# Leaving out the dummy matmuls that TensorE runs during the layer norms of a two-layer attention and expert kernel

### What does this kernel compute?

```python
def reference(x, ctx_512, ...):
    # layer 0: self attention (16 heads of 32) + MLP, then cross attention over the context + MLP
    x = x + _L0_xattn_ref(_layernorm(x), ctx_512, ...)
    # layer 0: h = x + norm(x) @ attn_w; 8 experts of width 512, silu(g) * u, top 2
    x = x + _L0_ffn_ref(_layernorm(x), ...)
    # layer 1: cross attention, 16 heads of 64
    x = x + _L1_xattn_ref(_layernorm(x), ctx_512, ...)
    # layer 1: self attention (16 heads of 8), norm, 8 experts, relu, top 2, norm
    x = x + _L1_ffn_ref(_layernorm(x), ...)
    return x

def _ln(x, g, b):
    m = jnp.mean(x, -1, keepdims=True)
    v = jnp.var(x, -1, keepdims=True)
    return (x - m) * jax.lax.rsqrt(v + 1e-05) * g + b
```

### Which lines change?

`keep_warm`, its constants and its calls are taken out: 2 dummies ahead of the first MLP, 3 ahead of layer 0's queries, 4 ahead of the second MLP, 6 and 4 ahead of the two norms of layer 0's experts, 6 ahead of layer 1's queries, and 3 and 5 in layer 1's last block. Nothing else is changed.

```diff
-            WARM_MLP = (2, 4)
-            WARM_QUERIES = (3, 6)
-            WARM_MOE = (6, 4)
-            WARM_L1 = (3, 5)
-
-            def keep_warm(n):
-
-
-                for _ in range(n):
-                    pe.matmul(PS[:, 0, 0:TOK], ident[0:TP, :], rows[:, :, :].rearrange("p r c -> p (r c)")[:, 0:TOK],
-                              start=True, stop=True)
-
-            def to_fm(src, idle=0):
-
-                keep_warm(idle)
+            def to_fm(src):
                 for t in range(TILES):
                     pe.wait_ge(tm_ready, tm.up())
                     ins = pe.transpose(PS[:, 7, t * TP:(t + 1) * TP], src[:, t, :], ident[0:TP, 0:TP])
...
-            def mlp(w, idle):
-                to_fm(hat, idle)
+            def mlp(w):
+                to_fm(hat)
...
-            mlp(w_a1, WARM_MLP[0])
+            mlp(w_a1)
...
-            to_fm(hat, WARM_QUERIES[0])
+            to_fm(hat)
...
-            mlp(w_a2, WARM_MLP[1])
-
-            to_fm(hat, WARM_MOE[0])
+            mlp(w_a2)
+
+            to_fm(hat)
...
-            to_fm(hat, WARM_MOE[1])
+            to_fm(hat)
...
-            to_fm(hat, WARM_QUERIES[1])
+            to_fm(hat)
...
-            to_fm(ta, WARM_L1[0])
+            to_fm(ta)
...
-            to_fm(tb, WARM_L1[1])
+            to_fm(tb)
```

More of the change, by code:

```diff
@@ L1856, in _ @@
             pe.wait_ge(consts_step, CONSTS)
-            to_fm(hat, 0)
+            to_fm(hat)
             pe.wait_ge(fm_ready, fm.up())
```

### What did one profiled run look like?

The page is one execution under the profiler, slowest core; times in us unless marked ns, Lnnn a source line. Parts: engine busy times, 40 slices in busy tenths (PEclk is TensorE's granted clock), DMA queues, the critical chain, the costliest instruction groups (busy, mean ns, idle before and its releaser), DMA issues.

```text
span 804.3 us, 12511 instructions
## 1 busy us (share of the span) xinstructions
PE 710.3 (88%) x4712; PEld 449.4 (56%) x4712; DVE 458.8 (57%) x1120; ACT 335.4 (42%) x500; POOL 287.0 (36%) x196
## 2 busy tenths in 40 slices
PE   1876799999999997889998999999999978687993
PEld 1563345555555544469984566555655535365883
DVE  7879875666655603576544855666566123547224
ACT  1643365555555462232214745444444532332330
POOL 4224360222210000203213888887788860001110
PEclk9998759999999997989999999999999998757997
DMA  9502000000000002102231000011100001000120
GB/s 240 113 1 63 1 1 1 13 2 13 13 13 13 13 13 79 52 1 79 80 78 38 21 21 13 21 32 32 33 2 13 13 13 53 0 2 26 56 75 11
DMA packets 24039, 27.30 MB, mean 34 GB/s; under 512 B 9010, under 2 KB 15642, under 8 KB 23986
## 3 DMA queue, kind: packets, MB, share of 16 engines
q1 hardware_dynamic: 23986, 26.59, 11.9%
HBM read 26.13 MB, written 0.28 MB: 33 GB/s over the span
## 4 chain that ended last, share of the span: by engine, by line
PE 69%; DVE 23%; ACT 3%; issue 3%; POOL 1%; DMA 1%; SPq 0%; DVEq 0%; ACTq 0%
PE PS L1695 18%; PE PS L1675 16%; PE PS L1645 8%; PE PS L1833 7%; PE PS L1818 7%; DVE mx L1146 4%; PE PS L1435 2%; DVE outs L1171 2%; PE PS L1427 2%; PE PS L1498 1%; DVE cst L1269 1%; PE PS L1707 1%; DVE Kblk L1035 1%; DVE hat L984 1%; PE PS L1790 1%
## 5 line engine op out<-in xcount | busy, mean ns | idle before, releaser
L1146 DVE TENSOR_REDUCE mx<-PS 128x1 f32<-128x500 f32 (+2 forms) x352 | 212.2, 649 | 110.9 <-PE PS L1645 109.6
L839 ACT ACTIVATE P<-PS 125x896 f32<-125x896 f32 x192 | 171.0, 917 | 176.8 <-PE PS L1675 162.8
L1645 PE MATMUL PS<-Kh,Qh 64*128 64x500 f32 (+1 forms) x448 | 129.1, 384 | 5.4 <-DVE mx L1146 2.4
L637 POOL TENSOR_TENSOR sums<-sums,P 125x896 f32<-125x896 f32 x48 | 101.3, 2110 | 35.7 <-ACT P L839 33.9
L1645 PEld LDWEIGHTS PS<-Kh,Qh 64*128 64x128 f32 x448 | 69.8, 193 | 77.0 <-issue 41.5
L667 POOL TENSOR_TENSOR wl<-we,wh 128x1024 fp32r<-128x1024 f32 (+1 forms) x16 | 30.0, 1883 | 220.1 <-DVE wh L1241 220.1
L1675 PE MATMUL PS<-Ql,Kh 64*125 64x448 f32 x384 | 99.5, 403 | 0.0
L1675 PE MATMUL PS<-Qh,Kh 64*125 64x448 f32 x384 | 83.2, 369 | 0.0
L1695 PE MATMUL PS<-P,craw 125*64 125x448 f32 x384 | 82.8, 552 | 0.0
L1695 PE MATMUL PS<-P,XX 125*64 125x448 f32 x384 | 82.6, 552 | 0.0
L1675 PE MATMUL PS<-Qh,Kl 64*125 64x448 f32 x384 | 77.6, 373 | 0.4 <-DMA Qh<-negT 0.4
(11 more groups left out here) (227 smaller groups left out, 969.1 us busy)
## 6 DMA issues: line engine op xcount, KB each, us to landing
we<-in_W SPq DMA_DIRECT2D x16, 256.0 KB, 2.6
rden<-inverses SPq DMA_DIRECT2D x28, 112.0 KB, 2.8
Y<-in_ctxT SPq DMA_DIRECT2D x8, 375.0 KB, 3.0
we<-in_gp SPq DMA_DIRECT2D x8, 256.0 KB, 2.7
we<-in_up SPq DMA_DIRECT2D x8, 256.0 KB, 3.3
we<-in_dp SPq DMA_DIRECT2D x8, 256.0 KB, 2.7
craw<-in_ctx SPq DMA_DIRECT2D x1, 2016.0 KB
wA<-in_a_li SPq DMA_DIRECT2D x3, 256.0 KB, 17.9
```

Of the source, the lines that this page charges most:

```text
L637: pool.tensor_tensor(sums[:, m % 2], sums[:, m % 2], P[:, 1, :, t, :], ALU.add).then_inc(pair_added, 1)
L839: sc.activation(P[:, n % 2, h2, :, :], PS[0:KP, 2 * h2:2 * h2 + 2, 0:HALF], ACT.Exp, scale=scale) \
L1146: v.tensor_reduce(dst, src, AX.X, ALU.max).then_inc(max_read[t], 1)
L1645: ins = pe.matmul(PS[:, max_bank(b, m, t), k * n:(k + 1) * n], q[:, r * 128:(r + 1) * 128], Kh[64 * t:64 * t + 64, b % 3, o:o + n], start= ...
```

### What were the times without the change?

| | before |
|---|---|
| time, median of 3 runs (lowest to highest) | 809.51 us (808.73 to 809.74) |
| the profiled execution's own time | 806.02 us |
| its span in the trace | 804.3 us |
| mean granted TensorE clock | 0.929 |
| TensorE matmuls, busy | 710.3 us (88%) x4712 |
| VectorE, busy | 458.8 us (57%) x1120 |
| ScalarE, busy | 335.4 us (42%) x500 |
| GpSimd, busy | 287.0 us (36%) x196 |

### What happened to the run time?

Run time went up by 1.0%.

| | before | after |
|---|---|---|
| time, median of 20 runs each (lowest to highest) | 808.59 us (800.48 to 812.68) | 814.58 us (810.47 to 820.98) |
| the profiled execution's own time | 806.02 us | 812.48 us |
| its span | 804.3 us | 810.7 us |
| mean granted TensorE clock | 0.929 | 0.905 |

The ratio is 1.0102, with an interval from 1.0079 to 1.0125: the kernel is slower by 1.0%, which is 8.2 us of 808.6. The medians of the table are only 6.0 us apart (0.7%), and the two profiled executions 6.4 us. So the direction is clear, and the size is 6 to 8 us.

A forecast was written before the change was run, and what follows sets the result against it. The prediction took TensorE to bound the kernel nearly everywhere, except during the eight norms, where VectorE sets the end. It summed 809.5 + 4.9 (transposes) + 1.8 (layer 1's queries) + 1 (expert layers) = 817 us, range 811.5 to 823 us.

The forecast's parts named there:

- The dummies are off the chain: At the norms: each group of dummies ends before its norm does, so taking them out directly gains about 0 us.
- The transposes run at half and lose 0.6 us at each of eight norms, 4.9 us: At all eight norms: the four transposes go from 1.09 to 1.7 us, all of it on the chain.
- The factor of 1.56: Linear matmuls, 0.61 us each at layer 0's queries against 0.39 us at layer 1's, taken as low against full clock.
- Layer 1's queries have a full clock to lose, 1.8 us: Behind layer 1's queries' norm: if half of the sixteen linear matmuls run at 0.61 us each, 1.8 us more.
- The expert layers lose 1 us, since VectorE's gate covers most of it: Gate and first expert products of the two expert layers: an estimated 1 us more, most being covered by VectorE's gate.
- Behind the other norms there is little left to lose: Matmuls behind most norms already run at the low clock, the same 4.9 us recurring, so little is lost there.

### Why was the prediction right in sign and size, and wrong in its largest term?

**The main cause.** With the dummies gone TensorE idles for 3.6 to 6.5 us at a norm, and behind most norms it then starts at 1.2 GHz instead of 2.4 GHz. That costs time above all at four of the eight norms, those of the two expert layers and of layer 1's queries. With the dummies left out at these four alone the kernel took 811.63 us, against 807.12 us of the kernel before run beside it (ratio 1.0064, interval 1.0033 to 1.0095), of the 1.0102 that leaving out all of them costs. Where the time goes is seen by setting the start of each of VectorE's 1120 instructions against its start in the profiled execution of before. The time in us that a stretch took more than there, in seven kernels that differ in their dummies only:

| stretch, by its place before | dummies there left out or tiny | dummies there kept |
|---|---|---|
| 340 to 356 us, norms of layer 0's experts | 1.26, 1.25, 1.25, 1.24 | -0.02, -0.02, 0.69 |
| 426 to 451 us, layer 1's queries | 1.73, 1.73, 1.76 | 0.00, 0.00, 0.00, 0.00 |
| 727 to 737 us, norm and gate of layer 1's experts | 0.37, 0.37, 0.36, 0.37 | 0.02, 0.02, -0.01 |
| 737 to 751 us, the experts' start behind it | 1.44, 1.44, -0.15, -0.15 | 1.12, 1.09, -0.11 |

So 1.25, 1.73 and 0.37 us go with the missing dummies, some 3.4 us together. The one exception, 0.69 us, is an execution whose clock was low at the gate's products though the dummies were there. The last row does not go with them: it is large or small with and without dummies, as the low stretches fall there.

**It is the array's work that counts.** With all 33 dummies in place but cut to 8 columns by 8, the kernel took 814.88 us against 807.12 us (1.0098), and the sixteen linear instructions of layer 1's queries took 7.88 us, as with none (7.86 us). With the six full dummies kept at this norm alone, they took 6.25 us. The Trainium skill, "TensorE: Matmul & The Clock Gate", "Part 1: The HAM clock gate", says that the throttled level is the default and that activity releases it; the traces agree on the activity, with 0.50 behind the tiny dummies and 1.00 behind the full ones.

**"The dummies are off the chain": right.** The prediction held that every group of dummies ends before its norm, so that removing 22 us of TensorE work saves nothing directly. At layer 1's queries TensorE's idle time ahead of the transposes went from 0.64 to 5.16 us, and VectorE's last scaling released it in both kernels.

**"The transposes run at half and lose 0.6 us at each of eight norms, 4.9 us": wrong, and the largest term.** The four transposes went from 1.09 to some 1.22 us at five of the eight norms, stayed at 1.09 and 1.13 us at layer 1's self attention and layer 0's queries, and went from 0.60 to 1.01 us ahead of layer 1's experts: 1.15 us in all eight, and not all of that reached the end. What was missed is that they do not run back to back. Each waits for a tile that VectorE writes, a tile starts each 0.26 us before and after, and so do the transposes, so that of one transpose's growth from 316 to 447 ns only the last one's 0.13 us reaches the chain. The factor of the clock was put on a stretch that another engine paced.

**The factor of 1.56 itself was misread, too.** The prediction took the eight products behind layer 0's queries, 4.87 us, for products at the low clock. The clock was 0.50 from 90 to 92 us but back at 1.00 before they ended (0.80 on the mean from 92 to 94 us). Where it was 0.50 throughout, eight such products took 6.17 us, 0.77 us each, against 0.39 us each at 1.00: a factor of 2.

**"Layer 1's queries have a full clock to lose, 1.8 us": right in the wait and nearly in size, the size partly by luck.** The sixteen products went from 6.25 to 7.86 us, 1.6 us more, and with the transposes' 0.13 us the stretch took 1.73 us more. The prediction had eight of the sixteen at 0.61 us each. In the trace about four ran at the low clock, at 0.75 us each, before the clock was back, some 3 us into them. Half as many products, each losing more, gave nearly the same sum.

**"The expert layers lose 1 us, since VectorE's gate covers most of it": too small.** The trace after shows 1.26 us at layer 0's and 1.81 us at layer 1's experts, of which 1.26 and 0.37 us go with the dummies by the table. What VectorE's gate covers is the wide expert products. The gate's own eight small products stand ahead of it on the chain, and they went from 0.95 to 1.66 us; at layer 0's experts the projection between the two norms added 0.35 us. The other 1.44 us at layer 1's experts depends on the execution. With dummies nowhere but at layer 1's queries that whole stretch took 0.22 us more, and with its own five dummies in place it took 1.13 us more in one kernel and 1.11 us in another.

**"Behind the other norms there is little left to lose": right at two norms, and at the other two only in some executions.** With the dummies left out ahead of the second MLP and of layer 1's self attention alone, the ratio was 0.9998 (0.9972 to 1.0025): the eight linear instructions of that MLP took 4.91 us with the dummies and 4.88 us without, starting at the low clock both times. With those ahead of the first MLP and of layer 0's queries left out alone it was 1.0018 (0.9999 to 1.0038). There the same kind of eight products took 4.96 and 4.78 us in one execution and 6.04 and 5.87 us in another, as the low stretch fell earlier or later. The prediction read one execution and took its 4.9 us for what always happens. The same page and part of the Trainium skill says that the monitor runs free of the kernel's start, so that the same kernel catches it at different points from run to run; the traces agree, with the first low stretch beginning at 36.0 us in the profiled execution after and at 48.4 us in that before, though the two kernels do the same up to 59 us.

So the sum came near by luck. It was 7.7 us, and the measured loss is 6.0 us between the medians and 8.2 us by the ratio. One term was too large by nearly 4 us, while the expert layers and the first two norms were put too low, and the placing of the low stretches added time that no term held.

**What stays open.** Measured alone, the expert layers and layer 1's queries cost 0.64%, the first MLP and layer 0's queries 0.18%, the second MLP and layer 1's self attention -0.02%: 0.80% together, against 1.02% with all left out. The 0.2% between them lies inside the intervals; whether the parts reinforce one another wasn't settled. The 3.4 us that the traces tie to norms are less than the 4.5 us between the medians with and without the dummies of the expert layers and layer 1's queries, and than the 6 to 8 us in all. What the remainder is made of, one trace of each kernel does not show.

### What carries over to other kernels?

Work that nobody reads can be worth its place when TensorE would otherwise idle through another engine's serial chain, but only where what follows is on the chain, is bound by TensorE, and found the clock high with the dummies in: look at the duration of the first products behind each gap, since some already run at the low level with them. Here removing 12 of the 33 dummies, those ahead of the two MLPs, layer 0's queries and layer 1's self attention, cost some 0.2% and perhaps nothing (ratio 1.0020, interval 0.9987 to 1.0053), and the 21 at the expert layers and layer 1's queries carried 0.6%. Dummies are no guarantee: in one execution with them in place the gate's products still took 1.66 us. A clock factor is to be put only on the part of a stretch that TensorE itself paces, and not on products that wait one by one for another engine. One execution shows one placing of the low stretches; small differences between two single traces have to be read against where those fall.

### What did the runs show of the hardware?

- At the low clock the wide products take twice as long: 0.77 us each (eight of 448 columns in 6.17 us at 0.50 throughout) against 0.39 us (sixteen in 6.25 us at 1.00). Groups that started low took less than twice their time where the clock came back within them (eight in 4.87 us), where each waited for another engine (four transposes from 1.09 to 1.22 us), or where they are short: the gate's eight from 0.95 to 1.66 us, the four transposes ahead of layer 1's experts from 0.60 to 1.01 us.
- After the 5 us gap at layer 1's queries the four transposes ran and the clock still stayed at 0.50, until about 3 us into the linear products. After 3.56 us without work at layer 1's self attention, in the same execution, the transposes ran at the full clock (1.09 us).
- Executions of one kernel differ by where the low stretches fall, and the time goes with the mean granted clock: without the dummies 810.47 us at 0.911, and 820.98 us at 0.896.
- Low stretches cost far less than their length: by the trace's clock records, from the first one on, they last 114 us in all before and 153 us after, and the span is only 6.4 us longer. Many of the added ones lie over gaps, as that from 339.8 to 356.8 us after, which spans the 4.89 us that TensorE idles ahead of the second expert norm's transposes.
- The clock records begin only at 21.1 us before and 22.3 us after, and ahead of them the views print 1.00 whatever the engine did. Before, four products of 448 columns took 3.35 us there, as at the low clock, and four of the same form 1.67 us a little later; first the window and the timeline at 17.5 us, then the later ones:

```profile
16.00:19.00 3.00, 1.50 (x2) 0.84 (x3) 2.79 (x14) 1.34 (x2) 0.00 (x0) 1.00 1.02 259
17.50 3.35 PE L1449 MATMUL PS<-yn,wA 128*128 128x448 f32 x4 [1.50 <-ACT yn L700]
...
22.39 1.67 PE L1449 MATMUL PS<-yn,wA 128*128 128x448 f32 x4
```
